# Products with values between the third and the fourth chunk of turned probabilities

## The edit

In each step, `turn_probs` is called twice: for chunks 0 to 2 ahead of `values`, and for chunk 3 behind it. The waits inside stay with their chunks and parts. The other engines' programs stay as they are.

```diff
-            def turn_probs(i):
+            def turn_probs(i, chunks):
                 pe.wait_ge(s_exp, i + 1)
                 if i == len(turned) - 2:
                     pe.wait_ge(s_qspread, 16 * 4 * H)
-                for q in range(NQ):
+                for q in chunks:
                     n = NQ * i + q
                     if n >= 3:
                         pe.wait_ge(*turned_copy(n - 3))
...
                 if LAG <= i < steps + LAG:
-                    turn_probs(i - LAG)
+                    turn_probs(i - LAG, range(NQ - 1))
                 if part < 3 and 0 <= ended < NT:
                     values(ended, part)
+                if LAG <= i < steps + LAG:
+                    turn_probs(i - LAG, range(NQ - 1, NQ))
```

## The computation

```python
q = (x @ Wq + bq).reshape(n, H, C)
k = (x @ Wk + bk).reshape(n, H, C)
v = (x @ Wv + bv).reshape(n, H, C)
attn = jnp.einsum('nhc,mhc->hnm', q, k) / np.float32(np.sqrt(C))
mask = adj == 0.0
neg = jnp.where(mask[None], -jnp.inf, attn)
m = jnp.max(neg, axis=-1, keepdims=True)
...
e = jnp.where(mask[None], 0.0, jnp.exp(neg - jnp.where(all_inf, 0.0, m)))
denom = jnp.sum(e, axis=-1, keepdims=True)
alpha = e / jnp.where(denom == 0.0, 1.0, denom)
out = jnp.einsum('hnm,mhc->hnc', alpha, v)
...
beta = jax.nn.sigmoid(jnp.concatenate([out, x_r, out - x_r], axis=-1) @ Wb)
return beta * x_r + (1.0 - beta) * out
```

## Where the time went without the edit

| | |
|---|---|
| median of 3 runs | 992.36 us (991.9 to 993.53) |
| the profiled execution | 994.72 us, span 993.0 us |
| TensorE matmul busy | 852.8 us (86%) |
| VectorE busy | 628.5 us (63%) |
| ScalarE busy | 524.5 us (53%) |
| 860 to 890 us: PE, DVE, ACT busy | 29.00, 26.04, 25.75 us of 30, granted clock 1.00 |

### Profiler output for the unedited kernel

One profiled execution on the slowest core, in us unless ns is written; L12 is line 12 of the kernel. 1 busy time (PEld: TensorE's weight loads), 2 busy tenths in 40 slices (PEclk: granted clock), 3 DMA queues, 4 the chain that ended last, 5 costly groups with the idle time before them and its releaser, 6 DMA issues.

```text
span 993.0 us, 15655 instructions
## 1 busy us (share of the span) xinstructions
PE 852.8 (86%) x5557; PEld 594.0 (60%) x5558; DVE 628.5 (63%) x2350; ACT 524.5 (53%) x920; POOL 224.0 (23%) x289
## 2 busy tenths in 40 slices
PE   6576676764787899999999999999899999999995
PEld 5466565663686455544455444444677777777774
DVE  5998799879976761110110122336778889898985
ACT  3876687764855520000000004224788888888885
POOL 1777767777774000000000000003000000000000
PEclk9665666555667999999999999999999999999998
DMA  5343334542322115432423400001921001010101
GB/s 188 130 123 109 99 122 138 105 122 51 93 54 74 36 58 176 127 87 103 127 85 106 127 21 23 2 1 43 195 60 36 32 23 44 22 45 23 44 2 44
DMA packets 32287, 77.00 MB, mean 78 GB/s; under 512 B 7504, under 2 KB 15056, under 8 KB 29776
## 3 DMA queue, kind: packets, MB, share of 16 engines
q1 hardware_dynamic: 25152, 60.77, 19.7%
q0 software_dynamic: 7056, 15.22, 6.6%
HBM read 60.23 MB, written 10.49 MB: 71 GB/s over the span
## 4 chain that ended last, share of the span: by engine, by line
PE 58%; DVE 16%; ACT 11%; issue 8%; POOL 4%; DMA 2%; SPq 0%; ACTq 0%; DVEq 0%; POOLq 0%
PE psum L965 19%; PE psum L981 6%; PE psum L1147 4%; PE psum L1159 4%; POOL pool_high L537 4%; DVE masked_scores L1779 4%; PE psum L688 3%; PE psum L1133 3%; ACT masked_scores L2154 3%; PE psum L931 3%; PE psum L630 2%; DVE pool_low L1313 2%; ACT diag L1948 2%; DMA pool_high<-d_rows_dram,column 2%; PE psum L919 2%
## 5 line engine op out<-in xcount | busy, mean ns | idle before, releaser
L537 POOL DMA_INDIRECT pool_high<-d_rows_dram,column x216 | 210.2, 973 | 96.8 <-issue 60.4
L965 PE MATMUL psum<-adjT,pool_low 128*128 128x512 f32 x384 | 166.3, 592 | 0.0
L1147 PE MATMUL psum<-ident,masked_scores 128*128 128x128 f32 x1024 | 131.7, 278 | 9.2 <-ACT pool_high L2150 5.7
L2154 ACT ACTIVATE masked_scores<-masked_scores,pool_high 128x2048 f32<-128x2048 f32 x64 | 128.5, 2007 | 16.7 <-DVE pool_high L1779 16.6
L688 PE MATMUL psum<-diag,pool_high 128*128 128x128 f32 x324 | 77.1, 418 | 63.6 <-ACT pool_high L1955 61.4
L1147 PEld LDWEIGHTS psum<-ident,masked_scores 128*128 128x128 f32 x1024 | 115.2, 141 | 25.0 <-ACT pool_high L2150 8.1
L965 PEld LDWEIGHTS psum<-adjT,pool_low 128*128 128x128 f32 x384 | 72.3, 190 | 87.5 <-issue 87.5
L688 PEld LDWEIGHTS psum<-diag,pool_high 128*128 128x128 f32 x324 | 67.6, 310 | 72.0 <-ACT pool_high L1955 46.6
L1664 DVE SCALAR_TENSOR_TENSOR pool_low<-psum,pool_low 128x512 f32<-128x512 f32 x12 | 8.3, 692 | 157.2 <-PE psum L965 157.2
L2012 ACT ACTIVATE pool_low<-psum 128x512 f32<-128x512 f32 x20 | 11.7, 595 | 168.4 <-PE psum L912 168.4
L1779 DVE CUSTOM_DVE_ANT_0 masked_scores<-psum,penalties_in 128x1024 f32<-128x1024 f32 x64 | 78.5, 1226 | 27.1 <-PE psum L1133 26.7
(11 more groups left out here) (308 smaller groups left out, 1518.0 us busy)
## 6 DMA issues: line engine op xcount, KB each, us to landing
pool_high<-in_adj_dram SPq DMA_DIRECT2D x16, 1024.0 KB, 5.2
pool_high<-in_adj_dram SPq DMA_DIRECT2D x32, 512.0 KB, 5.0
penalties_in<-penalties_dram SPq DMA_DIRECT2D x16, 512.0 KB, 3.3
penalties_dram<-penalties_low SPq DMA_DIRECT2D x16, 256.0 KB, 2.3
penalties_dram<-penalties_high SPq DMA_DIRECT2D x16, 256.0 KB, 4.9
pool_high<-d_rows_dram,column POOLq DMA_INDIRECT x216
k_stack<-qk_parts SPq DMA_DIRECT2D x8, 256.0 KB, 5.0
q_stack<-q_high SPq DMA_DIRECT2D x8, 192.0 KB, 4.5
```

Source lines behind the costliest of these rows:

```text
L537: gp.indirect_dma_start(out=gath[:, u % RING, j, :], out_offset=None, in_=d_rows, in_offset=bass.IndirectOffsetOnAxis(ap=column_for(n)[:, ...
L965: ins = pe.matmul(psum[:, 4 + n % 2, :], term_rows[k - 1][:, m, :], adjT[:, m, BANK * q:BANK * q + BANK], start=m == 0, stop=m == NT - 1)
L1147: ins = pe.transpose(psum[:, 4 + n % 3, PT * j:PT * j + PT], masked[:, i % MASKS, PT * m:PT * m + PT], eye)
L2154: ac.activation(masked[:, i % MASKS, :], masked[:, i % MASKS, :], ACT.Exp, scale=-1.0, bias=row_min[:, i % 4, 1:2], accum_out=den[:, t, h: ...
```

## On the chip

Run time went up by 2.0%.

The kernel takes 1013.52 us (median of 6 runs, 1012.16 to 1018.03) against 993.49 us (6 runs, 991.9 to 994.34): the ratio is 1.0198, with a 95% interval of 1.0172 to 1.0224, so it is about 20 us slower.

The account below looks back on a forecast made before the run. One chain per attention tile, about 17 us through all three engines, was taken as the bound. Terms of 0.4 + 0.84 + 0.1 us over 15 to 16 tiles gave about 20 us; forecast 1011 us, 8 in 10 between 1003 and 1018.

Parts of the forecast that it names:

- One chain per tile: Last 270 us, attention: one chain through VectorE, ScalarE and TensorE repeats about every 17 us; no work added, only waits count.
- the scores behind it come 0.4 us later: Step with values part 0: values wait for ScalarE's copy of chunk 1, 0.49 us more; scores 0.4 us later.
- VectorE's copy in the mixing step 0.84 us later: Step with scores from 883.23: VectorE's copy of chunk 3, ahead of mixing and masking, moves from 886.59 to 887.43.
- The copy puts masking off by 0.1 us in other steps: Other steps: VectorE's copy comes just when the next scores are ready, putting masking off 0 to 0.2 us; 0.1 summed.
- The sum, 1.34 us a tile, times 15 to 16 tiles: Attention tiles: 0.4 + 0.84 + 0.1 = 1.34 us each, about 20 us in all.
- The way to the other side: Values fill TensorE's 0.8 us wait before the fourth chunk: 13 us saved, 980 us; held unlikely, chance of faster 0.05.

## Looking back

### Why the prediction was right, and where its terms were off

In attention, every step of TensorE turns four chunks of probabilities, and VectorE copies the fourth; the products with values of a finished tile follow in three parts, one in each of three steps. The change puts each part ahead of the turn of the fourth chunk, and the kernel went from 993.49 to 1013.52 us.

The main cause is VectorE's in-order program. Once a tile, in the step with the third part (the mixing step), VectorE copies the fourth chunk and then mixes an old tile and masks the next scores. With the values ahead of the turn of this chunk, the copy, which had waited for nothing, waits 1.1 us, and all behind it moves. The new order in this step alone made 17 of the 20 us (ratio 1.0174); leaving TensorE's order as changed and letting VectorE mix before it copies left about 4 us (ratio 1.0036), although the same exchange in the kernel before is worth nothing (1.0011). The Trainium skill, page "PSUM — Partial Sum Buffer", section "Engine vs sequencer instructions", states that the queues of ScalarE and VectorE are strict FIFO. The trace agrees for VectorE: it sat idle for 1.11 us until the copy could start at 865.74 us, the mixing followed only at 866.35 us, and with the mixing put ahead it ran while the chunk was still being turned and waited for nothing.

Point by point, with what the prediction said, in short, in bold:

- **One chain per tile, about 17 us long, through all three engines; only longer waits count.** Right: busy times stayed (TensorE 852.8 and 848.7, VectorE 628.5 and 629.1 us), and the period went from 17.03 to 18.47 us.
- **In the step with the first part of the values, the scores behind it come 0.4 us later, since the values wait for a second copy of ScalarE and the turn is no longer hidden by it.** Right, slightly too large: 0.32 us in the trace (from the exponential 4.45 us before, 4.77 after), and 0.29 us a tile with the new order in this step alone (ratio 1.0051).
- **VectorE's copy in the mixing step 0.84 us later.** The mechanism was right and the term too small. It measured 1.26 us from the scores of that step (3.36 before, 4.62 after), 1.18 of it behind the masking. The prediction had put the copy 4.20 us after the scores, from 1.13 for the scores, 1.38 for three turns, 1.23 for the values and 0.46 for the last turn, a quarter of the 1.84 us that sixteen took. In the trace, start to start, the scores took 1.01 us, the three turns 1.40, the values 1.45, and the copy came 0.76 us after the fourth turn began: its last result after 0.66 us, the copy 0.10 us later (883.45 + 0.66 = 884.11, copy at 884.21). Two terms were mis-sized. The last turn was one, 0.30 us too small. The values were the other, 0.22 us too small: the 1.23 us came from rows of 40 products (the first and second part, 5 of 16 groups of keys each), and the third part has 48 (6 groups), in the kernel before as well as after.
- **The copy puts masking off by 0.1 us in other steps.** Not borne out as a net cost: masking starts 0.08 us later after the scores of the mixing step, but those scores come 0.14 us sooner after the ones before, -0.06 together. In the step with the second part, masking was put off by 0.34 us (0.88 us after the scores before, 1.22 after), and there it cost nothing on the chain. The new order in that step alone was not tried.
- **The sum, 1.34 us a tile, times 15 to 16 tiles.** Measured 1.44 us, but only 13 full distances carry it, plus 1.2 us up to the first mixing. The term too small and the count too large offset each other, so that the 20 us of the sum met the 20 us measured partly by luck. The forecast of 1011 us itself lies only 18.6 us above the 992.36 us it started from, a little under its own sum.
- **The way to the other side, values filling TensorE's wait of 0.8 us before the fourth turn.** It did not come, for the reason given: the values themselves wait for ScalarE's next copy, up to 1.3 us, and with the new order in the step of the first part alone the kernel was about 5 us slower (ratio 1.0051), not faster.

### What to carry to other kernels

Before work is moved on one engine to fill a wait, look at who consumes what is put off, and at what stands behind that consumer in its own in-order program: here a wait of 1.1 to 1.2 us ahead of one VectorE copy held up mixing and masking, and cost 1.28 us a tile, where a wait of 1.3 us on TensorE itself cost 0.29, as most of it took the place of an older one. Where a late result can't be avoided, put independent work of the consumer ahead of it, which brought back 1.21 of 1.44 us a tile. And size a consumer's new start from the last result of the producer, not from its share of a back-to-back stream (0.76 us against 0.46 here), and a moved group from its own row, as parts of one job need not be equal (1.45 us against 1.23 here).

### What the runs showed of the hardware that was not expected

A group of four turns of 128 x 128 (TensorE's turn of one chunk) lasts 0.66 us up to its last result, as the profile models it, but the scores behind it start 0.41 to 0.42 us after it did (875.12 to 875.54, 879.18 to 879.59). VectorE's copy, which waits for its end, starts 0.76 us after it did (883.45 to 884.21). So the same group is worth 0.46 us as a quarter of sixteen turns, 0.42 us to TensorE's next work, and 0.76 us to VectorE.

A gap of 0.2 us in TensorE's weight loads stands behind each part of the products with values, whichever group comes next, so it moved with the order. The waits of TensorE's weight load in the kernel before, 760 to 970 us, where the scores (L1133) follow the values, three times a tile:

```profile
PEld psum L1133 <- issue: 7.3, 37, 0.2
```

and those after, where the turn of the fourth chunk (L1147) follows instead; the count is four a tile here, as the step without values has a gap of 0.17 us before that turn too (887.02 us):

```profile
PEld psum L1147 <- issue: 8.6, 45, 0.2
```
